# First weight chunk multiplied in fp32, rows turned by a diagonal matmul, loads and preparation reordered

## What was changed

Chunk 0 is no longer split: it is multiplied in fp32 straight from the raw weights with a fp32 turned z (zT32), and the scales of products start with chunk 1. The row tiles are no longer multiplied by their roots: POOL multiplies the 128x128 identity by the root (diag), and TensorE turns x1 by a matmul with that diagonal. The epsilon of the second root is a 513th column of x1, so the accumulated squares need no further arithmetic ahead of the power. ScalarE writes turned z in fp32 times the conditioning scale; VectorE makes both fp16 parts from it, in one instruction each. The high part of chunk 1 is made on POOL. A first tanh on a column of ones stands ahead of the real one. The small vectors come with the linear weights in one load, chunk 1 is loaded ahead of chunk 0, and the order on VectorE, ScalarE and TensorE (with more warming matmuls) is new up to unit 2. The load of chunk 6 waits for the last product of chunk 0.

```diff
-WARM = [3, 2, 3]
+WARM = [4, 2, 3, 3, 2]
+RAW = 0
...
-GROUPS = [[0], [1], [2], [3], [4, 5], [6, 7, 8], [9, 10, 11], [12, 13], [14, 15]]
+GROUPS = [[1], [2], [3], [4, 5], [6, 7, 8], [9, 10, 11], [12, 13], [14, 15]]
...
-    sum_beside = {1: [4], 2: [5], 4: [6], 5: [7, 8], 6: [9], 7: [10], 8: [11], 9: [12], 10: [13, 14], 11: [15]}
-    scale_beside = {4: 4, 6: 5, 9: 6, 11: 7, 12: 8}
+    sum_beside = {0: [2], 1: [3], 2: [4], 3: [5], 4: [6], 5: [7, 8], 6: [9], 7: [10], 8: [11], 9: [12], 10: [13, 14], 11: [15]}
+    scale_beside = {1: 1, 2: 2, 4: 3, 6: 4, 9: 5, 11: 6, 12: 7}
     down_sum_beside = {3: [0], 4: [1, 2], 5: [3], 6: [4, 5], 7: [6], 8: [7]}
...
-        vec_col = sb("vec_col", [P, 3 * K + 1], F32)
+        early_f32 = w_down[:, :, :].rearrange("p j d -> p (j d)").bitcast(F32)
...
         w_col, b_col, lin_b_col = (vec_col[:, i * K:(i + 1) * K] for i in range(3))
         cond_sb = vec_col[:, 3 * K:]
         cond_col = sb("cond_col", [P, 6, K], F32)
...
             def load_up(c):
-                if c >= RAW_SLOTS:
-                    sp.wait_ge(w_lo_done, c - RAW_SLOTS + 1)
+                if c == RAW_SLOTS + RAW:
+                    sp.wait_ge(val_ready, last_unit_of_chunk[RAW] + 1)
+                elif c > RAW_SLOTS:
+                    sp.wait_ge(w_lo_done, c - RAW_SLOTS)
                 sp.dma_start(w_raw[:, c % RAW_SLOTS, :], up[c]).then_inc(raw_loaded[c % RAW_SLOTS], 16)
 
-            sp.dma_start(lin_sb, lin_wt).then_inc(lin_loaded, 16)
-            sp.dma_start(vec_col[:, :], vecs).then_inc(vec_loaded, 16)
-            for t in range(T - 1):
-                load_x(t)
+            sp.dma_start(lin_sb, lin_vecs).then_inc(lin_loaded, 16)
+            load_x(0)
+            load_x(1)
             sp.dma_start(norm_sb, norm_wt).then_inc(norm_loaded, 16)
+            load_up(1)
+            load_x(2)
+            load_x(3)
             load_up(0)
-            load_x(T - 1)
-            for c in range(1, RAW_SLOTS):
+            for c in range(2, RAW_SLOTS):
                 load_up(c)
             for i in range(DP):
                 sp.dma_start(down_raw[:, i * JP:(i + 1) * JP, :], down[:, i * JP:(i + 1) * JP, :]
...
 
-                pe.wait_ge(z_ready, t + 1)
+                pe.wait_ge(diag_ready, t + 1)
                 if t >= TH:
-                    pe.wait_ge(z_lo_done, K)
+                    pe.wait_ge(z32_done, K)
                 for k in range(K):
                     at = k % 2 * HALF + t % TH * P
-                    mm = nc.tensor.transpose(turn_ps[k // 2][:, at:at + P], z[:, t, k * P:(k + 1) * P], ident[:, :])
+                    mm = nc.tensor.matmul(turn_ps[k // 2][:, at:at + P], x1[:, t, k * P:(k + 1) * P], diag[:, t, :],
+                                          start=True, stop=True)
                 mm.then_inc(turned, 1)
+
+            def raw_products(u, g, bank, done):
+
+                j, toks = units[u]
+                if u == 0 and g == 0:
+                    pe.wait_ge(raw_loaded[j], 16)
+                for k in range(K):
+                    if g == 0:
+                        pe.wait_ge(z32_done, K * (toks.stop // HALF - 1) + k + 1)
+                    at = (g * K + k) * P
+                    mm = nc.tensor.matmul(bank[:, toks], w_raw[:, j, at:at + P], zT32[:, k, toks], start=(k == 0), stop=(k == K - 1))
+                mm.then_inc(done, 1)
 
             parts = [(0, 0), (1, 0), (0, 1)]
 
@@ -264,10 +290,15 @@
                 for n in some:
                     w_part, z_part = parts[n]
                     if g == 0 and j not in [c for c, _ in units[:u]]:
-                        pe.wait_ge([w_hi_done, w_lo_done][w_part], j + 1)
+                        if w_part:
+                            pe.wait_ge(w_lo_done, j)
+                        elif j == 1:
+                            pe.wait_ge(first_hi_done, 1)
+                        else:
+                            pe.wait_ge(w_hi_done, j - 1)
+                    if g == 0 and j == 1 and n != 1:
+                        pe.wait_ge([z_hi_done, z_lo_done][z_part], toks.stop // HALF)
                     for k in range(K):
-                        if g == 0 and u in (0, EARLY) and n != 1:
-                            pe.wait_ge([z_hi_done, z_lo_done][z_part], K * (toks.stop // HALF - 1) + k + 1)
                         mm = nc.tensor.matmul(bank[:, toks], w_up[:, j % UP_SLOTS, w_part, g, k, :], zT[:, z_part, k, toks],
                                               start=(n == 0 and k == 0), stop=(n == len(parts) - 1 and k == K - 1))
...
 
+            pe.wait_ge(warm_ones_ready, 1)
+            keep_warm(WARM[0])
+            pe.wait_ge(lin_loaded, 16)
+            pe.wait_ge(floors_set, 2)
+            for k in range(K):
+                mm = nc.tensor.matmul(small_ps[:, k:k + 1], lin_sb[:, k * P:(k + 1) * P], cond_sb, start=True, stop=True)
+            mm.then_inc(tar_ready, 1)
             pe.wait_ge(ones_ready, 1)
             pe.wait_ge(ident_ready, 1)
             pe.wait_ge(vec_done, 2)
-            pe.wait_ge(lin_loaded, 16)
-            for k in range(K):
-                mm = nc.tensor.matmul(small_ps[:, k:k + 1], lin_sb[:, k * P:(k + 1) * P], cond_sb, start=True, stop=True)
-            mm.then_inc(tar_ready, 1)
             spread_col(w_sq_ps, cond_col[:, 1, :], w_sq_spread)
+            keep_warm(WARM[1])
             pe.wait_ge(shift_step, 3)
             spread_col(shift_ps, cond_col[:, 5, :], shift_spread)
             pe.wait_ge(norm_loaded, 16)
             for k in range(K):
                 mm = nc.tensor.matmul(small_ps[:, K + k:K + k + 1], norm_sb[:, k * P:(k + 1) * P], cond_sb, start=True, stop=True)
             mm.then_inc(nscale_ready, 1)
-            spread_wsum(0)
-            pe.wait_ge(warm_ones_ready, 1)
-            keep_warm(WARM[0])
+            keep_warm(WARM[2])
             pe.wait_ge(zmax_own, 1)
             nc.tensor.transpose(zmax_row[:, 0:P], zs[:, 0:1].to_broadcast([P, P]), ident[:, :]).then_inc(zmax_spread, 1)
-            spread_wsum(1)
+            keep_warm(WARM[3])
             turn_z(0)
-            keep_warm(WARM[1])
+            keep_warm(WARM[4])
             turn_z(1)
-            spread_wsum(2)
-            keep_warm(WARM[2])
-
-
-            up_products(0, 0, gate_ps[0], gate_ready, range(2))
+            spread_wsum(0)
+
+
+            raw_products(0, 0, gate_ps[0], gate_ready)
             pe.wait_ge(centred, T)
-            up_products(0, 1, val_ps[0], val_ready, range(2))
-            up_products(0, 0, gate_ps[0], gate_ready, range(2, 3))
-            up_products(0, 1, val_ps[0], val_ready, range(2, 3))
+            raw_products(0, 1, val_ps[0], val_ready)
+
+            up_products(1, 0, gate_ps[1], gate_ready, range(1))
+            pe.wait_ge(x1_ready, T)
+            up_products(1, 1, val_ps[1], val_ready, range(1))
             for t in range(TH, T):
                 turn_z(t)
-
-            for u, (j, toks) in enumerate(units[1:], 1):
-                if u >= 2:
-                    pe.wait_ge(h_done, u - 1)
-                up_products(u, 0, gate_ps[u % 2], gate_ready)
-                if u == 1:
...
-                    spread_wsum(3)
+            up_products(1, 0, gate_ps[1], gate_ready, range(1, 3))
+            spread_wsum(1)
+            up_products(1, 1, val_ps[1], val_ready, range(1, 3))
+
+            for u, (j, toks) in enumerate(units[2:], 2):
+                products = raw_products if j == RAW else up_products
+                pe.wait_ge(h_done, u - 1)
+                products(u, 0, gate_ps[u % 2], gate_ready)
                 if u in scale_beside:
                     spread_wsum(scale_beside[u])
                 if u == last_unit_of_half[0] + 1:
@@ -367,9 +402,7 @@
                 if u == mean_unit:
                     pe.wait_ge(dsum_own, 1)
                     nc.tensor.matmul(small_ps[:, 0:1], ones[:, 0:P], dmean[:, 0:1], start=True, stop=True).then_inc(dsum_spread, 1)
-                if u == 1:
-                    pe.wait_ge(x1_ready, T)
-                up_products(u, 1, val_ps[u % 2], val_ready)
+                products(u, 1, val_ps[u % 2], val_ready)
 
             outputs_of_half = [range(TH), range(TH, len(outputs))]
             down_products(0, range(4), outputs_of_half[0])
...
                 act.wait_ge(x1_ready, t + 1)
-                nc.scalar.activation(z[:, t, :], x1[:, t, :], ACT.Square, accum_out=ssq[:, t:t + 1]).then_inc(ssq_ready, 1)
-
-            def z_hi(hf):
+                act.wait_ge(eps_set, 1)
+                nc.scalar.activation(spare_f32[:, t * (D + 1):(t + 1) * (D + 1)], x1[:, t, 0:D + 1], ACT.Square,
+                                     scale=1.0 / math.sqrt(D), accum_out=ssq[:, t:t + 1]).then_inc(ssq_ready, 1)
+
+            def z_32(hf):
                 act.wait_ge(turned, TH * (hf + 1))
-                act.wait_ge(z_scale_ready, 1)
+                act.wait_ge(scale_ready, 1)
                 for k in range(K):
```

(206 more changed lines are left out.)

7 lines of the change are left out of this document (3 added, 4 removed).

## What the kernel has to compute

```python
# x (2, 2048, 512); cond (2, 128); up_w (4096, 512); down_w (512, 2048)
def layer0(x):                                   # EPS 1e-5
    out = (x - mean(x)) * rsqrt(var(x) + EPS) * weight + bias
    return (out + tanh(cond @ lin_w.T + lin_b)) * weight + bias
def layer1(x):                                   # EPS 1e-6
    scale = cond @ norm_w.T + 1.0
    h = x * (scale * rsqrt(mean(x * x) + EPS))
    val, gate = split(h @ up_w.T)
    h = val * gelu(gate)
    y = act_quant(h) @ weight_quant(down_w).T    # 8-bit rows; weights -1, 0, 1
    return y + x
```

## Baseline

| quantity | value |
|---|---|
| time, median of 3 runs (lowest to highest) | 147.85 us (147.74 to 148.26) |
| span of the profiled execution, slowest core (core 4) | 146.0 us |
| spans of the 8 cores | 126.9 to 146.0 us |
| PE, DVE, ACT, POOL busy | 91%, 65%, 48%, 23% |
| mean granted TensorE clock, core 4 / core 0 | 0.849 / 1.000 |
| chain that ended last, PE's share | 81% |

### Profiler output for the unedited kernel

How to read it: one execution, slowest core, us unless ns; L and a number is a source line. 1 busy time by engine, 2 the same in 40 slices (tenths; PEclk the granted TensorE clock), 3 DMA queues, 4 the chain that set the end, 5 groups by cost and what they waited for, 6 DMA issues and landing times.

```text
span 146.0 us, 2357 instructions; the slowest of 8 cores (126.9 to 146.0 us)
## 1 busy us (share of the span) xinstructions
PE 132.2 (91%) x687; PEld 77.5 (53%) x687; DVE 94.6 (65%) x174; ACT 70.1 (48%) x119; POOL 32.8 (23%) x46
## 2 busy tenths in 40 slices
PE   0618996999999999999999999999999999999991
PEld 0607454985444444444544444447888888644660
DVE  1239978636640547615598987696658577888961
ACT  0045977866668594754619554043211115514900
POOL 2006787000000000000535055050952000000330
PEclk9999999988888888888888888888888888888887
DMA  3999999998704041340405000000000000000044
GB/s 105 172 315 299 311 363 335 337 294 265 218 20 144 0 144 27 117 141 4 148 7 141 0 0 0 0 0 4 0 0 0 0 7 0 0 0 0 0 148 144
DMA packets 4620, 15.36 MB, mean 105 GB/s; under 512 B 640, under 2 KB 896, under 8 KB 4096
## 3 DMA queue, kind: packets, MB, share of 16 engines
q1 hardware_dynamic: 4464, 15.08, 33.1%
q10 hardware_dynamic: 144, 0.13, 0.3%
HBM read 14.16 MB, written 1.05 MB: 104 GB/s over the span
## 4 chain that ended last, share of the span: by engine, by line
PE 81%; POOL 6%; DMA 4%; issue 2%; ACT 2%; DVE 1%; SPq 1%; POOLq 0%; DVEq 0%; ACTq 0%
PE val_ps L271 33%; PE gate_ps L271 33%; PE turn_ps L310 6%; PE val_ps L310 4%; DMA x<-x 4%; POOL z L500 3%; POOL rms L488 2%; PE wsum_ps L310 1%; POOL radicand L486 1%; PE wsum_ps L240 1%; ACT L436 1%; PE val_ps L246 1%; SPq L202 1%; DVE x L553 1%; ACT z L392 1%
## 5 line engine op out<-in xcount | busy, mean ns | idle before, releaser
L271 PE MATMUL gate_ps<-zT,w_up 128*128 128x256 f16 (+1 forms) x264 | 54.2, 361 | 0.4
L271 PE MATMUL val_ps<-zT,w_up 128*128 128x256 f16 (+1 forms) x264 | 53.6, 361 | 0.0
L271 PEld LDWEIGHTS gate_ps<-zT,w_up 128*128 128x128 f16 x264 | 28.2, 107 | 22.8 <-issue 20.0
L271 PEld LDWEIGHTS val_ps<-zT,w_up 128*128 128x128 f16 x264 | 28.4, 108 | 19.8 <-issue 16.8
L458 ACT ACTIVATE gelu<-gate_ps,w_deq 128x256 f32<-128x256 f32 (+1 forms) x22 | 12.5, 570 | 46.9 <-PE gate_ps L271 45.9
L629 DVE SCALAR_TENSOR_TENSOR h<-val_ps,w_deq,gelu 128x256 f32<-128x256 f32 (+1 forms) x22 | 13.3, 604 | 17.7 <-PE val_ps L271 17.0
L622 DVE SCALAR_TENSOR_TENSOR w_up<-w_raw,wscale,w_up 128x1024 f16<-128x1024 f32 x16 | 20.4, 1280 | 4.8 <-ACT w_up L412 4.6
L524 POOL TENSOR_SCALAR down_raw<-down_raw,dmean 128x1024 f32<-128x1024 f32 x8 | 10.4, 1305 | 46.0 <-DVE dmean L650 46.0
L412 ACT ACTIVATE w_up<-w_raw,wscale 128x1024 f16<-128x1024 f32 x16 | 18.1, 1138 | 0.9 <-DVE wscale L606 0.9
L406 ACT ACTIVATE w_up<-w_raw 128x1024 f16<-128x1024 f32 x16 | 16.7, 1046 | 0.5 <-DMA w_raw<-up 0.5
L518 POOL TENSOR_SCALAR w_down<-down_raw 128x1024 f16<-128x1024 f32 x8 | 8.3, 1044 | 21.5 <-DVE down_raw L656 21.5
(11 more groups left out here) (90 smaller groups left out, 113.7 us busy)
## 6 DMA issues: line engine op xcount, KB each, us to landing
w_raw<-up SPq DMA_DIRECT2D x16, 512.0 KB, 6.5
down_raw<-down SPq DMA_DIRECT2D x4, 1024.0 KB, 19.4
x<-x SPq DMA_DIRECT2D x4, 256.0 KB, 6.0
out<-x SPq DMA_DIRECT2D x3, 256.0 KB, 2.4
w_down<-lin_wt SPq DMA_DIRECT2D x1, 256.0 KB, 3.2
w_down<-norm_wt SPq DMA_DIRECT2D x1, 256.0 KB, 6.1
out<-x SPq DMA_DIRECT2D x1, 128.0 KB, 1.9
out<-x ACTq DMA_DIRECT2D x1, 128.0 KB, 2.1
```

Source lines behind the costliest of these rows:

```text
L271: mm = nc.tensor.matmul(bank[:, toks], w_up[:, j % UP_SLOTS, w_part, g, k, :], zT[:, z_part, k, toks], start=(n == 0 and k == 0), stop=(n ...
```

## Forecast, written ahead of the run

TensorE, busy without a break from about 25.9 us, sets the end by its stream's start and content. Effective start 23.3 becomes 19.9 (15.2 plus 1.7, about 1, and 2.0), gaining 3.4: 144.3 us, range 142.2 to 146.6.

## Measured

Change in run time: +0.68%.

The changed kernel takes 148.71 us (median, 148.53 to 149.14) where the kernel before took 147.98 us (147.74 to 148.26) beside it: the ratio is 1.0068, interval 1.0044 to 1.0093. It is slower by 0.7%. The ratio counts only executions in which the cores of both dies (cores 0 to 3 and 4 to 7) ran alike, so it is a little more than the 0.5% (0.73 us) between the two medians. The span of the slowest core (core 7) went from 146.0 to 147.3 us.

The account below looks back on a forecast made before the run.

Parts of the forecast that it names:

- a gain of 3.4 us: Start of TensorE's unbroken stream of products: effectively 19.9 us after the change instead of 23.3, all on the path.
- the start of the raw products: TensorE's first fp32 products of chunk 0: from about 15.2 us, instead of fp16 products from 19.84.
- the way to 148.6: Strongest counter-case: fp32 products at 0.6 us or more, 4.4 more in all, clock falling 8 us sooner (1.5); slower 0.06.
- The first layer: Preparation ahead of the turns: about 2 us earlier, with the table load off the chain to the tanh input.
- The first turn: First turn of a row tile on TensorE, by a diagonal matmul: done near 14.8 us.
- The length of the stream: TensorE's products: half-units of 2.62 us, plus 1.7 diagonal turns, about 1 of waits and 2.0 fp32 surcharge.
- fp32 surcharge: Chunk 0's products: eight at 0.45 us take 3.6 against 2.62 us, twice, so 2.0 us more.
- diagonal turns: Turns of row tiles by diagonal matmul, inside TensorE's stream: about 1.7 us added.
- waits: TensorE's stream waiting for the parts of chunk 1: about 1 us added.
- The second half: Turns of the second 256 rows: near 20 us, no longer stopping TensorE's stream for long.

## Afterwards

### Why the prediction was wrong

**The products started late, and TensorE's clock fell early.** The forecast was a gain of 3.4 us at the start of the steady stream of products; the profiled core instead started unit 4, from which both kernels do the same, 1.55 us later than before. Two steps make up this difference of 5.0 us. The larger is the start of the raw products, the fp32 products of chunk 0: forecast at 15.2 us, it came at 18.95, so 3.75 us of the forecast were never there. The other is the clock, 1.3 us, for which the sum had no term. The late start is why there is no gain to speak of; the early fall of the clock is most of the 1.55 us and more than the 0.7 us by which the medians differ. Nor is the kernel ahead where the clock stays up: there it is 0.6 us behind.

**The clock.** The changed kernel multiplies the first chunk for the first 256 rows in fp32 on real data from 18.95 to 22.5 us. Behind this the granted clock fell to 0.81 at about 23 us, where the kernel before kept the full 2.4 GHz until about 30.5. On a chip where the kernel before kept the full clock throughout (128.98 us), the changed kernel fell at 22.4 us on two cores and took 148.20; with these products alone multiplied by zeros, durations unchanged, no core fell and it took 129.62. That execution of the changed kernel also gives the price, as it has cores of both kinds. A core that fell, core 0, with its first raw product, the turn of the last row tile and unit 4:

```profile
18.11 1.97 PE L282 MATMUL gate_ps<-z,w_raw 128*128 128x256 f32 x8 [0.66 <-ACT z L433]
...
24.33 1.33 PE L269 MATMUL turn_ps<-q,x 128*128 128x128 f32 x8 [0.55 <-POOL q L529]
...
35.20 3.32 PE L302 MATMUL gate_ps<-zT,w_up 128*128 128x512 f16 x12
```

and one that did not, core 4:

```profile
18.75 1.97 PE L282 MATMUL gate_ps<-z,w_raw 128*128 128x256 f32 x8 [0.66 <-ACT z L433]
...
24.96 1.13 PE L269 MATMUL turn_ps<-q,x 128*128 128x128 f32 x8 [0.71 <-POOL q L529]
...
33.98 2.75 PE L302 MATMUL gate_ps<-zT,w_up 128*128 128x512 f16 x12
```

The first needed 17.09 us from its first raw product to unit 4, the second 15.23, and the other six cores are within 0.01 of one or the other: the early fall costs 1.9 us there. The kernel before on a core that kept the clock, core 0:

```profile
24.86 0.63 PE L256 MATMUL turn_ps<-ident,z 128*128 128x128 f32 x4 [0.80 <-POOL z L500]
...
33.29 2.75 PE L271 MATMUL gate_ps<-zT,w_up 128*128 128x512 f16 x12
```

needed 8.43 us for its last stretch up to unit 4, and one that fell at about 30.5 needed 9.02 (25.26 to 34.28): 0.6 us. The difference of the two prices, 1.3 us, is what the earlier fall adds, out of the 1.55 us that the profiled core lost by unit 4. The medians differ by 0.7 us only; the profiled pair lies somewhat wider apart than they do.

The Trainium skill, "TensorE: Matmul & The Clock Gate", section "Seeing it yourself", describes a peak-current limiter that takes a die to 13/16 of the clock and depends on the data, so that zeros do not trip it. The traces agree with both: 0.81 granted, and no fall with zeros in the first half-unit. They differ on "the whole die": on one die cores 0 and 1 fell and cores 2 and 3 stayed at 1.00.

**The forecast had this mechanism and gave it the wrong weight.** It said that if the clock fell earlier, part would be lost, and priced 8 us sooner at 1.5 us only in the sentence on the way to 148.6. The price was near the measured 1.3; it was no side case but came on all eight cores of the profiled execution and on at least six in every other, and it should have stood in the sum. That the time came out at 148.71, close to this 148.6, is luck: that way needed fp32 products of 0.6 us or more, and they took 0.45, and its own terms add up to about 148.2.

**The start of the raw products was forecast at 15.2 us and came at 18.95.** The first layer came 1.85 us sooner (11.00 for 12.85), as forecast; what was wrong lies behind it. The first turn was to be done near 14.8 and was done at 16.86. Its diagonal was ready at 14.59, about 0.8 us later than the first layer alone would give: ScalarE's squares of tile 0 began at 12.63, 1.63 us behind the first layer's start where it was 0.83 before (13.68 behind 12.85), since its copy of the conditioning scale now stands ahead of them and waits for TensorE until 12.48. The turn started later still, at 15.18, since TensorE works without a pause from 9.80 to 16.86 on its own order: the spread of the shift vector (1.09 us), the matmuls of the conditioning scale (1.50), the scale's maximum (0.21), two groups of warming matmuls (1.30 and 1.28), the turn. And it ran at half pace, 1.67 us for four matmuls where the next four took 0.91; the warming matmuls ahead of it too took 0.43 us each and those behind it 0.21. From the first turn to the raw products it was then 2.1 us and not 0.4: ScalarE's copy, which feeds them, waits for both turns of the first 256 rows. On other cores of the changed kernel, where tile 1 was loaded sooner (6.86 us for 8.32) and TensorE reached its full pace during the first turn, the raw products started as early as 16.87. How much leaving out the later warming matmuls would give was not measured; leaving out the first six, ahead of 8 us, changed the time by no more than 0.3 us.

**The length of the stream was right.** From the first raw product to unit 4 the forecast has four half-units (a chunk for 256 rows) of 2.62 us, 2.0 of fp32 surcharge, 1.7 for diagonal turns and about 1 of waits, 15.2 us in all; every core at full clock took 15.2. Forecast was 0.45 us for a fp32 product of 256 columns, and measured 0.45 (1.80 us for four), with half-units of 3.53 and 3.46 us in place of 2.62, so 1.75 us more. The diagonal turn takes 0.97 us for a tile in place of 0.46, 1.0 us more for the two of the second half. Together these 2.75 us are more than the 1.3 us by which the first product came sooner (18.75 against 20.07, both on cores at full clock) and the shorter waits behind it, and unit 4 starts at 33.98 against 33.29. Other cores of that execution at full clock started it at 32.10 to 33.53, so this is the loss of the slowest one, which sets the time. The forecast gain of 3.4 us was thus absent even at full clock: with zeros in the first half-unit the kernel is 0.6 us behind the kernel before. With chunk 0 in bf16 instead of fp32 the kernel took 128.72 us against 129.18.

**The second half was forecast to be turned near 20 us and its last turn came at 25.16, no sooner than before.** Most of this is the late start again; the stop in the stream, 0.7 us at full clock, is within the 1 us of waits forecast. It is there because VectorE's first-layer steps stand behind the weight maximum, which waits until 18.40 for a spread that TensorE does after both turns; the squares of tile 2 wait behind ScalarE's copy until 19.97; and GpSimd's steps, 0.55 and 0.37 us alone, took 0.83, 1.05 and 1.51 while VectorE made fp16 parts. The Trainium skill, "SBUF — State Buffer", section "SBUF: two separate sides", calls the port pair that VectorE and GpSimd share a lock held for the whole instruction. These stretched steps agree with it: the 0.55 us step became 1.51 beside VectorE's 1.39 us step on chunk 1's low part (22.57 to 23.96). With the second half prepared first, unit 4 started 1.0 us sooner and the kernel took 147.67 us in place of 148.20.

What stays open: whether the fp32 form or any earlier dense stream of real data trips the fall, since the bf16 kernel kept its clock on a chip where the changed kernel was not run; why some cores fall early and others do not with the same instructions and durations; and how far the spread between single cores in the start of their first product, 16.87 to 18.75 us in one execution, enters the medians.

### What to carry to other kernels

When a change starts dense real-data matmuls sooner or makes them fp32, price the granted clock in the sum: a fall that comes 7 us sooner cost 1.3 us here, and one that would not have come at all cost 19. Ablate with zeros in one short stretch of the moving data, durations kept, to tell the clock from the instructions, and measure the unaltered kernels beside it on the same chip: the kernel before took between 128.98 and 147.98 us on different ones. When preparation is moved forward, lay out every engine's order up to the last thing that the first product needs, at the pace that TensorE has there: here both turns and the warming matmuls ahead of them, and for the second half the last tile and not the first.
